# Two attentions with every matmul in array tiles of 64 by 64

**Trace summary.** The page is one execution under the profiler, slowest core; times in us unless marked ns, Lnnn a source line. Parts: engine busy times, 40 slices in busy tenths (PEclk is TensorE's granted clock), DMA queues, the critical chain, the costliest instruction groups (busy, mean ns, idle before and its releaser), DMA issues. The chain is left out here.

```text
span 2771.0 us, 41119 instructions; the slowest of 8 cores (2737.1 to 2771.0 us)
## 1 busy us (share of the span) xinstructions
PE 2615.3 (94%) x15395; PEld 813.3 (29%) x15395; DVE 2302.3 (83%) x3704; ACT 1522.3 (55%) x1719; POOL 1165.8 (42%) x793
## 2 busy tenths in 40 slices
PE   6999999999999999999996769999999999999997
PEld 2333333333333333333334422222222222222224
DVE  6899999999999989999978868888888888888842
ACT  4454544454445445444552245666666666666674
POOL 4577777777777777777874700000000000000000
PEclk7999999999999999999988969999999999999998
DMA  1000000000000000000000000000000000000000
GB/s 55 1 1 1 1 1 1 1 1 1 1 1 1 1 1 1 1 1 1 1 2 1 1 1 1 1 1 1 1 1 1 1 1 1 1 1 1 1 1 9
DMA packets 1527, 7.02 MB, mean 3 GB/s; under 512 B 304, under 2 KB 816, under 8 KB 1200
## 3 DMA queue, kind: packets, MB, share of 16 engines
q1 hardware_dynamic: 1040, 3.00, 0.4%
q10 hardware_dynamic: 288, 1.40, 0.2%
HBM read 3.76 MB, written 0.59 MB: 2 GB/s over the span
## 5 line engine op out<-in xcount | busy, mean ns | idle before, releaser
L705 ACT ACTIVATE probs<-ps 128x1024 f32<-128x1024 f32 x1296 | 1294.3, 1023 | 915.6 <-PE ps L1071 587.6
L1469 DVE TENSOR_REDUCE mxp<-ps 128x1 f32<-128x512 f32 x2448 | 1571.1, 684 | 271.8 <-PE ps L1020 263.5
L1030 PE MATMUL ps<-probs,arena 128*64 128x512 f32 x5184 | 1369.9, 629 | 4.5 <-ACT osb L686 4.5
L1020 PE MATMUL ps<-arena,QA 64*128 64x512 f16 x2448 | 516.2, 389 | 44.9 <-DVE QB L1360 18.8
L559 POOL TENSOR_TENSOR acc<-acc,probs 128x592 f32<-128x592 f32 (+1 forms) x288 | 428.0, 1486 | 269.6 <-ACT probs L705 268.0
L559 POOL TENSOR_TENSOR acc_odd<-acc_odd,probs 128x592 f32<-128x592 f32 (+1 forms) x288 | 503.9, 1750 | 6.1 <-ACT probs L705 5.4
L578 POOL TENSOR_TENSOR X<-X,tmp 64x512 f32<-64x512 f32 x34 | 47.5, 1397 | 1074.7 <-ACT tmp L725 1073.3
L1454 DVE TENSOR_TENSOR acc<-acc,probs 128x432 f32<-128x432 f32 (+1 forms) x612 | 467.9, 764 | 4.6 <-ACT probs L705 0.8
L1030 PEld LDWEIGHTS ps<-probs,arena 128*64 128x64 f32 x5184 | 292.5, 138 | 601.6 <-issue 516.7
L1071 PE MATMUL ps<-QA,arena 64*128 64x512 f16 x2592 | 425.8, 396 | 0.0
L1071 PE MATMUL ps<-QB,arena 64*128 64x512 f16 x1296 | 274.3, 396 | 0.0
(11 more groups left out here) (186 smaller groups left out, 1149.1 us busy)
## 6 DMA issues: line engine op xcount, KB each, us to landing
X<-image SPq DMA_DIRECT2D x3, 768.0 KB, 13.9
par<-params ACTq DMA_DIRECT2D x1, 1136.5 KB, 14.1
out_dram<-arena SPq DMA_DIRECT2D x4, 144.0 KB, 2.0
par<-params ACTq DMA_DIRECT2D x1, 235.0 KB, 7.3
arena<-X SPq DMA_DIRECT2D x2, 24.0 KB, 1.8
```

Of the source, the lines that this page charges most:

```text
L705: act.activation(probs[:, n % SLOTS, :], S[n % 2], ACT.Exp).then_inc(probs_ready, 1)
L1020: pe.matmul(bank, QA[side(e), to % QBUF, qt * P:(qt + 1) * P], KH[side(e), at(kc * QC, QC)], start=True, stop=True).then_inc(max_ready[rin ...
L1030: mm = pe.matmul(OB[side(t), :], VX[:, 2 * p + t, :], probs[:, (cg * PAIRS + p) % SLOTS, t * QC:(t + 1) * QC], start=p == 0, stop=p == PAI ...
L1469: dve.tensor_reduce(mxp[:, cg % 2, qt, at(HV * kc + e, 1)], bank_of("max", cg, v, e), AX.X, ALU.max).then_inc(max_taken[b], 1)
```

**Timings so far.**

- time, median of 3 runs: 2698.1 us
- span of the profiled execution, slowest core: 2771.0 us (cores 2737.1 to 2771.0)
- TensorE (PE) busy: 2615.3 us, 94%, 15395 matmuls
- weight loads (PEld) busy: 813.3 us, 29%
- VectorE (DVE) busy: 2302.3 us, 83%
- ScalarE (ACT) busy: 1522.3 us, 55%
- GpSimd (POOL) busy: 1165.8 us, 42%
- mean granted TensorE clock of the slowest core: 0.937

**Reference program.**

```python
# layer 0: attention with 64 channels in keys, queries and values
g_x = conv1x1(x, g_w, g_b).reshape(b, c, n).transpose(0, 2, 1)
theta_x = conv1x1(x, theta_w, theta_b).reshape(b, c, n).transpose(0, 2, 1)
phi_x = conv1x1(x, phi_w, phi_b).reshape(b, c, n)
attn = jax.nn.softmax(jnp.einsum('bnc,bcm->bnm', theta_x, phi_x), axis=-1)
y = jnp.einsum('bnm,bmc->bnc', attn, g_x)
# ... 1x1 convolution, batch norm, + x
# layer 1: dynamic 3x3 filter, leaky ReLU, 9x1 convolution, + x
# layer 2: attention with 8 channels in keys and queries, 32 in values
s = jnp.einsum('bki,bkj->bij', f, g)
A = jax.nn.softmax(s, axis=-1)
o = jnp.einsum('bcj,bij->bci', h, A)
o = jnp.einsum('kc,bcn->bkn', Wv, o) + bv[None, :, None]
# ... gamma * o + x
# layer 3: group norm, gate and update, scan over columns and then over rows, + x
```

**Modification.** Each matmul of scores and maxima becomes two, one for each half of its 128 output partitions. Each values matmul (128 keys, 512 queries) becomes four of 64 keys and 256 queries, into two banks of sums, one for each half of the keys; ScalarE copies both banks out in one instruction and GpSimd adds them. The projection of the output then has weights with zeros for the other half (not shown), and shares its bank with the spread reciprocals. PSUM is dealt anew: in the first attention four banks of scores, two of sums and a ring of two; in the second three of scores, two of sums and a ring of three. In the second attention the unit of scores and exponentials is one tile of keys, not a pair. The order on TensorE alternates tile by tile between scores, one maximum and the values of one tile.

```diff
-RING = (4, 5, 7)
+RINGS = (6, 7), (5, 6, 7)
+SUMS = (4, 5), (3, 4)
+SBANKS = (0, 1, 2)
+TILES = NKT
+SAHEAD = 2
...
+            def join_halves(cg):
+
+                pool.wait_ge(o_taken, cg + 1)
+                pool.wait_ge(proj_out, cg + 1)
+                pool.tensor_tensor(osb[:, 0:QC // 2], osb_parts[:, 0, :], osb_parts[:, 1, :], ALU.add).then_inc(o_joined, 1)
...
-                act.activation(osb[:, :], OB, ACT.Copy).then_inc(o_taken, 1)
+                act.activation(osb_parts[:, :, :], OB[cg // LCH], ACT.Copy).then_inc(o_taken, 1)
...
+                def exponentials_of_tile(g):
+
+
+                    act.wait_ge(tile_scores, 2 * (g + 1))
+                    act.activation(tprobs[:, g % TSLOTS, :], ps[:, SBANKS[g % len(SBANKS)], :], ACT.Exp).then_inc(tile_probs, 1)
...
-                    for e in range(HV):
-                        bank = claim("max", to, v, e)
-                        pe.matmul(bank, QA[side(e), to % QBUF, qt * P:(qt + 1) * P], KH[side(e), at(kc * QC, QC)], start=True,
-                                  stop=True).then_inc(max_ready[ring["max", to, v, e][0]], 1)
...
+                    bank = claim("max", to, v, e)
+                    for half in range(HV):
+                        pe.matmul(bank[side(half), :], QA[side(e), to % QBUF, at(qt * P + C * half, C)], KH[side(e), at(kc * QC, QC)],
+                                  start=True, stop=True).then_inc(max_ready[ring["max", to, v, e][0]], 1)
+
+            def values_of(cg, i, probabilities):
+
+
+                if i == 0:
                     wait(pe, o_taken, cg)
-                for t in range(2):
-                    mm = pe.matmul(OB[side(t), :], VX[:, 2 * p + t, :], probs[:, (cg * PAIRS + p) % SLOTS, t * QC:(t + 1) * QC],
-                                   start=p == 0, stop=p == PAIRS - 1)
-                mm.then_inc(pv_done, 1)
...
+                for half in range(HV):
+                    for r in range(HV):
+                        mm = pe.matmul(ps[side(half), SUMS[cg // LCH][r], 0:QC // 2], VX[side(r), i, :],
+                                       probabilities[side(r), at(half * QC // 2, QC // 2)], start=i == 0, stop=i == TILES - 1)
+                        if i == TILES - 1:
+                            mm.then_inc(sums_done, 1)
...
             def attend0():
...
+                    for half in range(HV):
+                        tile = at((p * KT if n < 3 else 0) + C * half, C)
+                        mm = pe.matmul(ps[side(half), 2 * (p % FRESH) + t, :], keys[side(t), tile], queries[side(t), :],
+                                       start=p < FRESH and n == 0, stop=stop, skip_group_check=p >= FRESH)
+                        if stop:
+                            mm.then_inc(scores_ready, 1)
...
                 def chunk(cg, first, last):
-                    for p in range(0, PAIRS, 2):
...
-                        maxima(cg, p)
-                        if p + 2 < PAIRS:
-                            scores(cg, p + 2)
-                            scores(cg, p + 3)
...
-                        maxima(cg, p + 1)
-                        values(cg, p)
-                        values(cg, p + 1)
...
+                    for p in range(PAIRS):
+                        n = cg * PAIRS + p
+                        to = divmod(n + 1, PAIRS)
+                        if n + 1 < LCH * PAIRS:
+                            scores_begin(*to)
+                        maxima_of(cg, p, 1)
+                        if n > 0:
+                            values(n - 1, 0)
+                        if n + 1 < LCH * PAIRS:
+                            scores_end(*to)
+                        maxima_of(cg, p, 0)
+                        if n > 0:
+                            values(n - 1, 1)
...
             def attend1():
...
                 def chunk(cg, first, last):
-                    for p in range(PAIRS):
-                        if p + 1 < PAIRS:
-                            scores(cg, p + 1)
...
-                        maxima(cg, p)
-                        if p > 0 or not first:
-                            values(cg - (p == 0), (p - 1) % PAIRS)
...
+                    begin = (cg - LCH) * TILES
+                    for i in range(TILES):
+                        p, t = divmod(i, HV)
+                        if begin + i + SAHEAD < LCH * TILES:
+                            scores(begin + i + SAHEAD)
+                        maxima_of(cg, p, 1 - t)
+                        if i > 0 or not first:
+                            values(begin + i - 1)
```

More of the change, by code:

```diff
@@ L108, in ring_order @@
             for p in range(PAIRS):
-                if p == QUERIES_AT and cg + 2 < end:
+                for e in (1, 0):
+                    for to, v in steps_at(cg, p):
+                        yield "max", to, v, e
+                    if att == 1 and p == 0 and e == 1 and cg + 2 < end:
+                        yield "queries", cg + 2
+                if p == 0 and att == 0 and cg + 2 < end:
                     yield "queries", cg + 2
-                for to, v in steps_at(cg, p):
-                    for e in range(HV):
-                        yield "max", to, v, e
                 if cg > base:
@@ L124, in ring_order @@
         yield "spread", end - 1
-        yield "out", end - 1
 def ring_places():
-    places, newest, maxima, turn = {}, [None] * len(RING), [0] * len(RING), 0
+    n = max(map(len, RINGS))
+    places, newest, maxima, products, turn, until = {}, [None] * n, [0] * n, [0] * n, 0, [0] * n
     for key in ring_order():
-        at_end = key[0] in ("den", "spread", "out") and key[1] % LCH == LCH - 1
-        b = len(RING) - 1 if at_end else turn % len(RING)
+        att = int(len(key) > 1 and key[1] >= LCH)
+        at_end = key[0] in ("den", "spread") and key[1] % LCH == LCH - 1
+        b = len(RINGS[att]) - 1 if at_end else min(range(len(RINGS[att])), key=lambda i: until[i])
+        until[b] = turn + (2 if key == ("queries", att * LCH + 2) else 1) * HOLDS[att][key[0]]
         turn += 1
@@ L137, in ring_places @@
             maxima[b] += 1
-        places[key] = b, newest[b], maxima[b]
+            products[b] += 2
+        places[key] = b, newest[b], maxima[b], products[b]
         newest[b] = key
@@ L407, in conv_seq @@
         S = [ps[:, 2 * j:2 * j + 2, :].rearrange("p a b -> p (a b)") for j in range(2)]
-        OB = ps[:, 6, :]
+        OB = [ps[:, s[0]:s[1] + 1, 0:QC // 2] for s in SUMS]
+        tprobs = probs[:, :, :].rearrange("p a (t q) -> p (a t) q", t=HV)
         ring = ring_places()
         def bank_of(*key):
-            return ps[:, RING[ring[key][0]], :]
+            att = int(len(key) > 1 and key[1] >= LCH)
+            return ps[:, RINGS[att][ring[key][0]], :]
         zeroed = sem("zeroed")
@@ L425, in conv_seq @@
         proj_taken = sem("proj_taken")
-        max_ready = [sem(f"max_ready{b}") for b in range(len(RING))]
-        max_taken = [sem(f"max_taken{b}") for b in range(len(RING))]
+        max_ready = [sem(f"max_ready{b}") for b in range(len(RINGS[1]))]
+        max_taken = [sem(f"max_taken{b}") for b in range(len(RINGS[1]))]
         fm_ps = [sem(f"fm_ps{i}") for i in range(3)]
@@ L583, in attend0 @@
                     for p in range(PAIRS):
+                        if p == JOIN_AT and cg > 0:
+                            join_halves(cg - 1)
                         add_sums(cg, p)
@@ L587, in attend0 @@
                     join_sums(cg)
+                join_halves(LCH - 1)
             def attend1():
-                for cg in range(LCH, 2 * LCH - 1):
-                    finish(1, (cg - LCH) // HV, cg % HV, cg)
+                for cg in range(LCH, 2 * LCH):
+                    join_halves(cg)
+                    if cg < 2 * LCH - 1:
+                        finish(1, (cg - LCH) // HV, cg % HV, cg)
             attend0()
@@ L752, in attend0 @@
                         exponentials(cg * PAIRS + p)
-                        if p == 1 and cg > 0:
+                        if p == 0 and cg > 0:
                             take_o(cg - 1)
@@ L984, in project_queries @@
                 bank = claim("queries", cg)
-                pe.matmul(bank, wt("f" if att else "th")[side(b)], X[side(b), c * QC:(c + 1) * QC], start=True,
-                          stop=True).then_inc(q_ps, 1)
+                for half in range(HV):
+                    pe.matmul(bank[side(half), :], wt("f" if att else "th")[side(b), side(half)], X[side(b), c * QC:(c + 1) * QC],
+                              start=True, stop=True).then_inc(q_ps, 1)
             def max_row(cg):
@@ L1009, in first_pass, with maxima_of @@
                         mm.then_inc(fm_ps[where], 1)
-            def maxima(cg, p):
+            def maxima_of(cg, p, e):
                 for to, v in steps_at(cg, p):
@@ L1039, in project_out, with project_out_and_spread @@
+            def project_out_and_spread(cg):
+                pe.wait_ge(rcol_ready, cg + 1)
+                pe.wait_ge(o_joined, cg + 1)
```

(96 more changed lines are left out.)

122 lines of the change are left out of this document (55 added, 67 removed).

**Effect.** The kernel now needs 3.1% less time.

The kernel after takes 2615.2 us (median of 4 runs, 2612.2 to 2618.1) against 2698.1 us: a ratio of 0.9694, 95% interval 0.968 to 0.9709, so 83 us less. The forecast was 148 us less.

What follows compares the result with a forecast made beforehand. The prediction took TensorE to bound both attentions, with idle array inside its busy time. Savings of 97 us in the second and 52 us in the first sum to 149 us, giving 2550 us, range 2470 to 2690.

Steps and rivals of the forecast that it cites:

- The drains go: Values of the second attention: changing tile shape drains TensorE, losing some 0.25 us a pair; one shape throughout removes that.
- Others then stop it at 1.40 us, 97 us saved: Second attention: VectorE and ScalarE then limit a pair to 1.40 us, from 1.55; 648 x 0.15 = 97 us saved.
- Its VectorE time: Second attention: VectorE needs 244.4/300 x 1.55 = 1.26 us a pair.
- 0.08 us a pair, 52 us saved: First attention: a pair gets 0.08 us shorter, 648 x 0.08 = 52 us saved.
- At best 0.19 us go, by VectorE's 1.94 us of work: First attention: VectorE has 1.94 us of work in a 2.13 us pair, so at best 0.19 us go.
- A pair takes 2.13 us: First attention before the change: 200/94 = 2.13 us a pair, read from the profile rows.
- Denser work may lower the granted clock: First attention: the granted clock is already 0.94, and denser work may lower it; no separate size given.
- If the weight loads no longer hide: Fp32 weight loads, about 0.1 us, each serving 256 columns: if exposed, 2830 us; slower by over 0.2% had chance 0.16.
- the other case: Exposed weight loads: four groups a pair lose 0.1 us each against about 0.12 us regained; 130 us net loss, 2830 us.

**Why the prediction was right in direction, with a saving too large by 65 us.**

**The main cause of the measured 83 us** is the second attention, where no matmul of the loop changes the array's shape any more. With the second attention changed alone the kernel took 2577.3 us, 121 us less than before; with its values put back on 128 rows by 64 columns, all else as changed, it took 2952.3 us. The change in the first attention gave 38 us back (2615.2 against 2577.3 us). The forecast was 2550 us, 148 us less.

- *"The drains go": right.* The forecast read the loss round the values from the gaps in the timeline, some 0.25 us a pair; with the values' shape put back, a round trip between 64 by 64 and 128 by 64 cost 0.27 us, and the second attention's pair, which had one round trip (between 64 by 128 and 128 by 64), fell from 1.55 to 1.29 us.
- *"Others then stop it at 1.40 us, 97 us saved" in the second attention: too small.* It saved 121 us. The plain pair, one with no small work of the chunk beside it (projections, denominators, reciprocals), takes 1.29 us, what the forecast itself had worked out for TensorE alone, and no other engine stops it at 1.40. That would be 648 x 0.26 = 168 us; but what a chunk takes above 36 plain pairs, at the small work between chunks, rose from 4.0 us (59.8 - 36 x 1.55) to 6.7 us (53.1 - 36 x 1.29), which took 18 x 2.7 = 49 us back. The forecast had no term for that, so 97 us lies near 121 us partly by luck. Its VectorE time was too low as well: 244.4 of 300 us belong to 181 pairs (the exponentials of that stretch), 1.66 us each with the small work, so VectorE had 1.35 us of work a pair, not 1.26 us. It still fits in the plain pair only because a reduction starts every 0.65 us: it is level with TensorE there (276 of 300 us busy over all, ScalarE 238), and which of the two would stop a faster loop first was not tested.
- *"0.08 us a pair, 52 us saved" in the first attention: this step failed.* Its size was right for a plain pair, which fell from 1.85 us to between 1.73 and 1.77 us. But it priced only TensorE's drains and VectorE's load, and put at nothing the pairs in which something else holds TensorE, though the ring fell from three banks to two so that the values could have two banks of sums. What a chunk takes above 36 plain pairs rose from 4.3 us (70.9 - 36 x 1.85) to 10.1 us (73.1 - 36 x 1.75), and a chunk became 2.2 us longer, 40 us in all. Two parts of that are seen. While denominators or reciprocals hold one of two banks, each maximum waits for the reduction before it, and scores and values wait behind it: pairs of 2.6 to 3.9 us. The new first attention without the chunk's output in the ring took 86 us less than with it (2528.9 us), with the pairs of that stretch back at 1.75 us; some 26 us of it, by an estimate of 1.5 us of TensorE's time a chunk, are the work itself. And VectorE's fold of a chunk's sums, at the same place in its program, now takes 1.93 us, not 0.68 us. It starts just after a sum on GpSimd where it used to start just before, and in both orders the one of the two that starts second is the long one. The pair behind it takes 3.5 us, about 30 us in all, with or without the chunk's output in the ring. That a bank less can cost so much is shown for the old order alone: with two banks instead of three it took 105 us more (2682.4 us, with the remainder of the queries moved one step). The new order with three banks was not run.
- *"At best 0.19 us go, by VectorE's 1.94 us of work": wrong as a bound.* A share of busy time over a stretch counts the small work of the chunk too; in the plain pairs two reductions and a sum follow each other every 1.73 to 1.77 us.
- *"A pair takes 2.13 us" in the first attention: read at a granted clock of 0.94.* At 1.00 the old code takes 70.9 / 36 = 1.97 us on average, small work included, so less was to be had there than the row showed.
- *"Denser work may lower the granted clock": it did not.* The mean is 0.965 in the runs after and 0.967 to 0.969 in those before, and 0.99 to 1.00 within both attentions after.
- *"If the weight loads no longer hide": they hide.* Eight fp32 loads take 0.37 us and lie under the matmuls that run beside them; all weight loads together rose from 29% to 62% of the span, and the plain pair still takes the 1.29 us of its streaming. The price given for the other case does not follow from its own terms: four groups at 0.1 us less the 0.12 us that came back are 0.28 us a pair, 363 us for 1296 pairs and not 130.

The missing 65 us are thus 90 us in the first attention (52 forecast as saved, 38 lost), less the 24 us that the second gave beyond the forecast; that the two errors partly cancel is luck.

What stays open: how the first attention's loss divides between the ring and the fold (a maximum also waits for a bank behind the fold), what the first attention in one shape would take with a third bank, and what the second would take in the old order with one shape. The sums use only half of each of their two banks. Putting the small work into the free halves was not tried: the Trainium skill (PSUM — Partial Sum Buffer, "PSUM bank collisions raise a hardware error") says that TensorE writing a bank which another engine reads on the same partitions at the same time is an error; no run here shows it.

**What to carry to other kernels.**

Where a loop mixes matmuls of different tile shapes, read the gaps at the change of shape in the timeline: here 0.27 us a round trip, and giving every matmul of the loop the smallest common shape removed it, at twice the instructions or more. Before a change that takes a PSUM bank from a shared ring, count how many banks are left while the rare, slow users hold one: here, with one left, TensorE, which takes its program in order, needed 2.6 to 3.9 us instead of 1.75 us for each of four pairs. Look also at what an average over a stretch hides: in both attentions the plain pairs gained what the array's work promised, and the pairs with small work beside them lost part of it or more. Price a change stage by stage; here one stage gave 121 us and the other took 38 us back, and the better kernel (2577 us) is half of the change.

**What the runs showed of the hardware beside that.**

- Scores and maxima on different rows of the array start 0.02 us apart and end together, and the values start 0.22 us after them; before, the maxima started 0.23 us after the scores.
- Halving the columns of VectorE's reductions made its sums slower, 653 to 949 ns in the kernel after and 704 to 1143 ns from the old code of the first attention to its lightened form. What makes them slower was not tested; in all four kernels GpSimd sums the other columns of the same tiles beside it.
- VectorE's fold of a chunk's sums, 128 by 512, takes 0.68 us in the old order, where it starts 0.04 us before a sum on GpSimd, which then takes 1.94 us; in the new order it starts 0.20 us after a sum on GpSimd, which takes 1.57 us, and takes 1.92 us itself. All but the last two of the 18 folds of each kernel are like that: the one that starts second ends late.
